# Loading and laying out the opening tables of a two-layer gated cross-attention kernel in another order

**Profiler page.** How to read it: one execution, slowest core, us unless ns; L and a number is a source line. 1 busy time by engine, 2 the same in 40 slices (tenths; PEclk the granted TensorE clock), 3 DMA queues, 4 the chain that set the end, 5 groups by cost and what they waited for, 6 DMA issues and landing times.

```text
span 1626.2 us, 27236 instructions
## 1 busy us (share of the span) xinstructions
PE 1283.1 (79%) x8884; PEld 811.9 (50%) x8885; DVE 1066.0 (66%) x2382; ACT 1032.5 (63%) x1788; POOL 96.7 (6%) x128
## 2 busy tenths in 40 slices
PE   4657556677888788788887877876769999999992
PEld 2435435444444344344443443422236669999992
DVE  4497797798898988988989889765740005221212
ACT  0121221288979879889789798899779993333330
POOL 1000000000000000000000000000320000130003
PEclk8767777789999999999998999887669999999996
DMA  6930000000000000000000000006124335574543
GB/s 207 366 117 0 0 0 0 0 1 3 0 3 1 3 11 1 2 2 0 2 0 11 2 0 3 3 0 247 62 95 139 103 127 173 192 239 170 192 158 114
DMA packets 54264, 111.84 MB, mean 69 GB/s; under 512 B 6952, under 2 KB 42152, under 8 KB 46632
## 3 DMA queue, kind: packets, MB, share of 16 engines
q1 hardware_dynamic: 51112, 102.44, 18.3%
q0 software_dynamic: 3072, 8.39, 1.5%
HBM read 80.04 MB, written 30.67 MB: 68 GB/s over the span
## 4 chain that ended last, share of the span: by engine, by line
PE 30%; ACT 24%; issue 23%; DVE 17%; ACTq 2%; POOL 1%; DMA 1%; SPq 1%; DVEq 0%; POOLq 0%
ACT arena L615 20%; PE pa L1792 8%; PE pf L1811 7%; PE pr L1641 4%; PE pf L1619 2%; DVE arena L1002 2%; DVE arena L997 2%; ACT arena L585 2%; DVE arena L863 2%; ACT arena L679 1%; PE pf L1579 1%; DVE arena L866 1%; PE pf L1599 1%; ACTq L615 1%; POOL arena L555 1%
## 5 line engine op out<-in xcount | busy, mean ns | idle before, releaser
L615 ACT ACTIVATE arena<-arena 128x512 f32<-128x512 f32 x1248 | 779.6, 735 | 72.1 <-PE pr L1641 53.6
L1641 PE MATMUL pr<-arena 128*32 128x512 f32 x2496 | 358.5, 649 | 107.6 <-ACT arena L615 107.4
L679 ACT ACTIVATE arena<-pa,arena 128x128 f32<-128x128 f32 x368 | 104.9, 411 | 156.9 <-PE pa L1792 155.7
L1641 PEld LDWEIGHTS pr<-arena 128*32 128x32 f32 x2496 | 60.9, 112 | 252.9 <-ACT arena L615 197.2
L1792 PEld LDWEIGHTS pa<-arena 128*128 128x128 f32 x1472 | 172.1, 194 | 12.7 <-issue 10.1
L1792 PE MATMUL pa<-arena 128*128 128x128 f32 x1472 | 174.8, 278 | 0.6 <-DVE arena L1367 0.6
L1811 PE MATMUL pf<-arena 128*128 x736 | 167.6, 381 | 0.0
L1811 PEld LDWEIGHTS pf<-arena 128*128 128x128 f32 x736 | 136.4, 190 | 25.8 <-issue 9.2
L566 ACT ACTIVATE arena<-arena 128x1232 f32<-128x1232 f32 x32 | 39.3, 1229 | 163.4 <-DVE arena L866 163.4
L1367 DVE COPY arena<-pf 128x256 f32<-128x256 f32 x46 | 19.5, 425 | 158.2 <-PE pf L1781 158.2
L1375 DVE TENSOR_TENSOR arena<-pf,arena 128x256 f32<-128x256 f32 x46 | 19.5, 425 | 147.0 <-PE pf L1811 144.9
(11 more groups left out here) (256 smaller groups left out, 1717.1 us busy)
## 6 DMA issues: line engine op xcount, KB each, us to landing
arena<-in_w SPq DMA_DIRECT2D x54, 1024.0 KB, 5.0
rows_d<-arena SPq DMA_DIRECT2D x1, 16640.0 KB, 55.3
arena<-rows_d SPq DMA_DIRECT2D x46, 128.0 KB, 4.1
outs_d<-arena SPq DMA_DIRECT2D x46, 128.0 KB, 1.9
arena<-in_x SPq DMA_DIRECT2D x2, 1024.0 KB, 11.3
out<-arena SPq DMA_DIRECT2D x8, 256.0 KB, 2.4
rho_d<-arena SPq DMA_DIRECT2D x64, 20.0 KB
arena<-rho_d SPq DMA_DIRECT2D x4, 320.0 KB, 3.3
```

Of the source, the lines that this page charges most:

```text
L615: nc.scalar.activation(ring[:, k % RING, :], feat_t[:, u, c, :], ACT.Tanh, bias=col).then_inc(h_ready, 1)
L679: v = nc.scalar.activation(hid_t[par][:, n], hid_acc[:, n], ACT.Gelu_apprx_tanh, bias=bias_up[:, bass.ds(e * FC + f, 1)])
L1641: v = mm(pr[32 * j:32 * j + 32, :], window[:, c, 31 - r:63 - r], ring[:, kk % RING, :], start=r == 0 and c == 0, stop=last)
```

**Old kernel.**

- time, median of 3 runs: 1623.05 us (1622.61 to 1627.78)
- profiled execution: 1628.07 us, span 1626.2 us
- busy: PE, DVE, ACT: 1283.1 us (79%), 1066.0 us (66%), 1032.5 us (63%)
- 72 to 330 us (four tiles without tanh): DVE busy 216.24 of 258 us, granted PE clock 0.74
- 330 to 1170 us (fused with layer 1's tanh): ACT busy 729.50 of 840 us, granted PE clock 0.93
- 1170 to 1626 us (the rest of layer 1 and the experts): PE busy 409.17 of 456 us, granted PE clock 0.94

**Task.**

```python
x = x + tanh(g_xattn[0]) * attention(layernorm(x), ctx, mask)        # 16 heads of 16
x = x + tanh(g_ffn[0])   * product_key_ffn(layernorm(x))             # dense + picked experts
# layer 1: for every row f and context row t
h   = tanh(ctx @ Ws + feat @ W + b)          # (rows, 154, 256)
rho = h @ w  (masked by q_masks)             # (rows, 154)
att = softmax(rho)
x   = x + tanh(g_xattn[1]) * (tanh((att @ ctx) @ Wcw + bcw) * feat + tanh((att @ ctx) @ Wcb + bcb))
x = x + tanh(g_ffn[1]) * top2_of_8_experts(layernorm(x))
```

**Patch.** The 19 small tables are split: eight stay on SP's queue, in another order, and eleven are issued by ScalarE on its own queue under a second semaphore `tables_in`. TensorE and VectorE start on the eight; VectorE waits for the eleven before it adds the values' bias, and ScalarE before its first tanh. `layer1_setup` stands behind the two shifts of the first attention instead of ahead of them. VectorE takes `ffn_best(0)` ahead of `att_q(1)`.

```diff
-        CONSTS = 19
+        CONSTS = 8
+        TABLES = 11
...
-            small = [(ident, t["ident"]), (ctx_t, t["ctx_t"]), (wk, t["wk_t"]), (wv, t["wv_t"]), (w_txt, t["w_txt"]),
-                     (even_odd, t["even_odd"]), (bk, t["bk"]), (bq, t["bq"]), (b_txt, t["b_txt"]),
-                     (w_rho, t["w_rho"]), (w_router, t["w_router"]), (before, t["before"]), (gate_w, t["gate_w"]),
-                     (gate_bias, t["gate_bias"].partition_broadcast(P)), (q_mask, t["q_mask"].partition_broadcast(P)),
-                     (bias_up, t["bias_up"]),
-                     (bv, t["bv"].partition_broadcast(P)), (bo, t["bo"].partition_broadcast(P)),
-                     (gate[:, 0:4], t["gates"].partition_broadcast(P))]
+            small = [(ctx_t, t["ctx_t"]), (w_txt, t["w_txt"]), (wk, t["wk_t"]), (wv, t["wv_t"]), (b_txt, t["b_txt"]),
+                     (bk, t["bk"]), (ident, t["ident"]), (even_odd, t["even_odd"])]
             assert len(small) == CONSTS
             for dst, src in small:
                 sp.dma_start(dst, src).then_inc(consts_in, 16)
...
         @block.scalar
         def _(act):
-            act.wait_ge(consts_in, 16 * CONSTS)
+            tables = [(gate[:, 0:4], t["gates"].partition_broadcast(P)), (bv, t["bv"].partition_broadcast(P)),
+                      (gate_w, t["gate_w"]), (bq, t["bq"]), (bo, t["bo"].partition_broadcast(P)),
+                      (q_mask, t["q_mask"].partition_broadcast(P)), (w_rho, t["w_rho"]),
+                      (gate_bias, t["gate_bias"].partition_broadcast(P)), (w_router, t["w_router"]),
+                      (before, t["before"]), (bias_up, t["bias_up"])]
+            assert len(tables) == TABLES
+            for dst, src in tables:
+                act.dma_start(dst, src).then_inc(tables_in, 16)
+            act.wait_ge(tables_in, 16 * TABLES)
             nc.scalar.activation(gate[:, 4:8], gate[:, 0:4], ACT.Tanh).then_inc(gates_on, 1)
...
             dve.wait_ge(setup_mm, 3)
             dve.wait_ge(ones_set, 1)
+            dve.wait_ge(tables_in, 16 * TABLES)
             bv_h = bv.rearrange("p (h e) -> p h e", h=H)
...
                 att_q(i)
-                layer1_setup()
                 att_shift(i, 0)
                 att_shift(i, 1)
+                layer1_setup()
                 att_scale(i)
...
             att_xn_t(1)
+            ffn_best(0)
             att_q(1)
-            ffn_best(0)
             ffn_limits(0)
```

More of the change, by code:

```diff
@@ L244, in build @@
         consts_in = sem("consts_in")
+        tables_in = sem("tables_in")
         weights_in = sem("weights_in")
```

**After the run.** Faster: a run takes 0.50% less time than it did.

The kernel after takes 1614.81 us (median; 1613.25 to 1618.64) where the kernel before takes 1622.83 us beside it (1621.83 to 1627.8): ratio 0.9950, 95% interval 0.9937 to 0.9963, 8.0 us less. The profiled execution has a span of 1616.8 us against 1626.2. Executions of one kernel fall into two groups by the mean clock granted to TensorE: the kernel before took 1624.0 us on average in 26 executions at 0.911 to 0.912 and 1629.2 us in 5 at 0.898 to 0.899, and both profiled executions are at the lower clock (0.899 and 0.903).

The account below looks back on a forecast made before the run. The prediction took the opening's serial chain into one VectorE-bound loop as the bound; 4.7 + 5.65 + 1.6 = 12 us saved, with some tenths perhaps lost in hand-offs, gave 1611.5 us, range 1606.5 to 1617.

Parts of the forecast that it names:

- The mechanism: Opening, a serial chain into one VectorE-bound loop: time taken from it moves everything behind forward, 12 us in sum.
- the first two terms: Opening: 4.7 us from TensorE's earlier start and 5.65 us from layer 1's tables leaving the chain.
- Start of TensorE, 4.7 us forecast: Kernel start: with eight tables on SP's queue, TensorE starts at 8.8 us instead of about 13.5, saving 4.7 us.
- the same landing time puts the start at 8.7 us: Kernel start: last of eight issues over at about 4.5 us, landing time 4.25 us as before; start rounded to 8.8.
- Layer 1's tables, 5.65 us forecast: Ahead of the first shift: 5.65 us on VectorE fit into its 10.23 us wait after the second shift.
- The picks, 1.6 us forecast: Tile 0's score copy starts at 70.4 us instead of 72.58; query additions (about 0.6 us) still follow; about 1.6 us go.
- nothing behind would wait instead: Behind the opening: no new wait takes the gain, as the four following tiles have VectorE busy 216 of 258 us.
- The feared loss to the granted clock of the last stage: Last stage: clock falling from 0.94 to 0.90 adds 18 us, about 1629 us in all; chance of slower 0.03.

**Why the prediction was right in direction and gave too much.**

The forecast was 1611.5 us (1606.5 to 1617), 12 us less by three terms: 4.7 us for TensorE's earlier start with eight tables instead of 19 to wait for, 5.65 us for layer 1's tables taken off the chain, 1.6 us for tile 0's picks ahead of tile 1's queries. Measured were 1614.8 us, inside the range: 8.0 us less. The mechanism held, a serial opening whose saved time moves everything behind it forward; the first two terms came to about half.

**The main cause of the gain.** The opening is one serial chain, and it became 7.46 us shorter up to the first shift of the loop (82.59 to 75.13 us). 2.8 us of it come from the earlier start with fewer tables to wait for (up to the mask of tile 0), 3.0 us from layer 1's tables that no longer stand ahead of the first shift, 1.5 us from the stretch with tile 0's picks. The split of the tables alone and the move of layer 1's tables alone each made the kernel faster (ratios 0.9979 and 0.9972); the picks alone did not move the ratio (1.0001).

**Start of TensorE, 4.7 us forecast, 2.55 measured.** The step that failed was "the same landing time puts the start at 8.7 us": the last of the eight tables was taken to land 4.25 us after its issue, as the last of the 19 had. (That time runs from the start of the issue, at about 4.0 us, so the rule itself gives 8.3 us; and it was that of a broadcast table.) The last of the eight was issued at 5.50 us and landed 5.43 us later. The cause is the second queue, most of all the tables broadcast over the partitions that it puts in flight beside the eight: with all tables on SP's queue and the eight first, the last of them landed 2.75 us after its issue, TensorE started at 6.80 us and the kernel took 1610.02 us; with only plain tables on the second queue it started at 7.96 us; with the five broadcast tables ahead of the eight on the one queue it started at 12.28 us. The second queue's eleven issues would have been 5.2 us of SP's time behind the eight, and nothing waited for them: on one queue the values' bias was added at 17.11 us, against 21.23.
"DMA: Bandwidth & Descriptors" of the Trainium skill, section "Issuing engines are not separate DMA queues", says that transfers of the scalar and sync engines run on the same 16 DMA engines and that a second issuer saves only the time of issuing. The runs agree that the second queue did not bring the eight in sooner (TensorE started at 10.97 us against 6.80 with one queue); that it brought them in 4.2 us later is a cost that the page does not state.

**Layer 1's tables, 5.65 us forecast, 2.99 measured.** They do fit into VectorE's wait behind the second shift (10.23 us of waiting became 4.44), but not all of them had been on the chain: TensorE's scores for the first shift ran underneath them, 2.6 us at the lower of its two clocks. Without the tables VectorE waits 2.64 us for these scores, and 5.65 - 2.64 is 3.0. With layer 1's tables alone moved, in an execution where TensorE ran the scores at the higher clock, the wait was 1.52 us and the gain 4.1. Only the part of a moved stretch that outlasts the work beneath it leaves the chain.

**The picks, 1.6 us forecast, 1.49 measured in the opening.** The term was right in size there, but it is not shown in the time of the whole change: putting the picks back in the kernel after gave 0.9955 against 0.9950. Alone they gave 1.0001 (0.9988 to 1.0014), with 7 of 10 executions at the lower mean clock against 5 of 31 of the kernel before; at equal clock they were 1.3 and 2.7 us faster.

**The rest.** The forecast said that nothing behind would wait instead. The 8.0 us of the medians agree with the 7.46 us of the opening, within the interval of the ratio (6.0 to 10.2 us of 1622.83). The feared loss to the granted clock of the last stage did not come: its 456 us had 0.94 in the profiled executions of before and after alike, with 409.2 and 409.4 us of TensorE. Executions at the lower mean clock do take longer (1629.2 against 1624.0 us of the kernel before), but in the profiled executions the stretch whose clock differs lies near the end of layer 1's tanh, ahead of that stage.

**What to carry to other kernels.**

When several loads end one wait, look at what else is in flight and not only at the number of issues: eleven tables on a second queue, slow broadcast loads among them, put the start off by 4.2 us here (about 3.0 of it with the broadcast loads), while their issues on the first queue would have delayed nothing behind the urgent ones. One queue in the order of need beat two. Before a block is moved off a chain, subtract what the other engines do underneath it; that work stays and becomes the new wait. Let the first consumer wait for its own operands alone: on two queues TensorE began 4.7 us earlier when it waited for two tables instead of eight. And when a small change shows no gain, compare executions at the same granted clock before calling it worthless.

**What the runs showed of the hardware that was not expected.**

With broadcast loads of 413 KB ahead on the queue the DMA engines were busy for only 0.19 and 0.33 of two stretches of 2 us, at 59 and 113 GB/s, and the issues behind took up to 1.16 us instead of 0.43.

The same code behind the opening does not take the same time in every execution. From the first tanh of layer 1 to the end of the span it took 1296.5 us in the profiled execution of after and 1289.9 us in that of the kernel with the broadcast tables first on one queue. The page and the timeline of ScalarE, after:

```profile
span 1616.8 us, 27236 instructions
```

```profile
320.30 6.24 ACT L620 ACTIVATE arena<-arena 128x512 f32<-128x512 f32 x10 [12.05 <-DVE arena L1066]
```

broadcast tables first:

```profile
span 1612.4 us, 27236 instructions
```

```profile
322.55 6.24 ACT L620 ACTIVATE arena<-arena 128x512 f32<-128x512 f32 x10 [12.04 <-DVE arena L1066]
```

A tanh that starts 2.25 us later belongs to the execution that ends 4.4 us earlier. The difference goes with TensorE's clock in 65 us near the end of layer 1's tanh, from 780 us behind the first tanh on (columns as above), after and then broadcast tables first:

```profile
1100.30:1165.30 65.00, 48.68 (x252) 17.35 (x252) 40.34 (x167) 54.88 (x91) 14.50 (x15) 0.66 0.35 142
```

```profile
1102.55:1167.55 65.00, 39.15 (x252) 13.31 (x252) 44.62 (x173) 56.32 (x93) 18.27 (x18) 0.82 0.42 164
```

Over the profiled executions of all the kernels here, those with a granted clock of 0.63 to 0.66 in this stretch took 1296.5 to 1297.1 us from the first tanh to the end, those with 0.73 to 0.82 took 1289.8 to 1293.0. What sets the clock there is not shown. So differences of 1 to 2 us in the opening, such as that of the picks, are read from the marks of the opening or between executions at the same clock.
